# Order of loads, VectorE and ScalarE work at the beginning, the border of the halves and the end of a transformer block

**Profiler page.** How to read it: one execution, slowest core, us unless ns; L and a number is a source line. 1 busy time by engine, 2 the same in 40 slices (tenths; PEclk the granted TensorE clock), 3 DMA queues, 4 the chain that set the end, 5 groups by cost and what they waited for, 6 DMA issues and landing times.

```text
span 2471.8 us, 36379 instructions; the slowest of 8 cores (2465.3 to 2471.8 us)
## 1 busy us (share of the span) xinstructions
PE 2433.4 (98%) x12019; PEld 1140.2 (46%) x12019; DVE 1688.7 (68%) x2177; ACT 997.7 (40%) x1537; POOL 94.2 (4%) x161
## 2 busy tenths in 40 slices
PE   6999999999999999999999999999999999999998
PEld 5444444444444444444444444444444444444444
DVE  6766668757764778777665566686677547777775
ACT  5333457334444444432222234752344444444321
POOL 0000000000011000000000000000000110000000
PEclk9999999999999999999999999999999999999999
DMA  6544247452267564238762221665322862222575
GB/s 209 152 146 154 79 122 166 156 170 86 111 112 143 140 196 151 86 111 310 223 212 95 89 86 69 160 148 171 137 86 98 157 138 91 96 88 102 187 248 162
DMA packets 163396, 348.63 MB, mean 141 GB/s; under 512 B 90674, under 2 KB 123488, under 8 KB 132752
## 3 DMA queue, kind: packets, MB, share of 16 engines
q1 hardware_dynamic: 141152, 190.87, 25.4%
q0 software_dynamic: 22064, 155.45, 21.0%
HBM read 194.24 MB, written 61.87 MB: 104 GB/s over the span
## 4 chain that ended last, share of the span: by engine, by line
PE 94%; DMA 3%; DVE 1%; issue 1%; ACT 1%; SPq 0%; DVEq 0%; ACTq 0%
PE pq L751 48%; PE pb L751 43%; DMA xpre<-x 1%; DMA xbuf<-x 1%; PE pb L869 1%; PE pq L892 1%; PE pb L853 0%; DVE bn L1207 0%; PE pb L907 0%; DMA X<-xop 0%; DMA vT_s<-Vb 0%; DVE bn L1234 0%; DVE wdf L938 0%; ACT raw L1334 0%; ACT xn_b L1518 0%
## 5 line engine op out<-in xcount | busy, mean ns | idle before, releaser
L751 PE MATMUL pq<-X,wdf 128*128 128x512 bf16 x2832 | 633.3, 379 | 1.0 <-DMA X<-xop 1.0
L751 PE MATMUL pb<-X,wdf 128*128 128x512 bf16 x2528 | 569.3, 380 | 1.7 <-ACT snap L1374 1.7
L751 PEld LDWEIGHTS pq<-X,wdf 128*128 128x128 bf16 x2832 | 276.2, 98 | 331.5 <-issue 1.6
L751 PEld LDWEIGHTS pb<-X,wdf 128*128 128x128 bf16 x2528 | 244.9, 98 | 287.5 <-issue 5.9
L962 DVE TENSOR_TENSOR wdf<-raw 128x3072 bf16<-128x3072 bf16 (+2 forms) x182 | 337.9, 1857 | 21.9 <-DMA raw<-wd 6.8
L1334 ACT ACTIVATE raw<-raw,zp_t 128x1024 bf16<-128x1024 bf16 (+2 forms) x240 | 284.2, 1228 | 62.3 <-DVE wdf L938 62.3
L751 PE MATMUL pb<-X,raw 128*128 128x512 bf16 x1200 | 274.5, 379 | 0.6 <-ACT raw L1334 0.6
L938 DVE TENSOR_TENSOR wdf<-raw 128x2048 bf16<-128x2048 bf16 (+2 forms) x182 | 234.5, 1288 | 0.0
L751 PE MATMUL pq<-act,wdf 128*128 128x512 bf16 x1056 | 233.1, 379 | 0.0
L751 PE MATMUL pq<-X,raw 128*128 128x512 bf16 x944 | 214.7, 379 | 0.0
L1374 ACT ACTIVATE snap<-pq 128x512 f32<-128x512 f32 x83 | 49.6, 597 | 409.0 <-PE pq L751 375.5
(11 more groups left out here) (171 smaller groups left out, 2204.3 us busy)
## 6 DMA issues: line engine op xcount, KB each, us to landing
raw<-wg POOLq DMA_DIRECT2D x44, 1024.0 KB, 5.0
raw<-wu POOLq DMA_DIRECT2D x44, 1024.0 KB, 5.0
raw<-wd POOLq DMA_DIRECT2D x16, 1536.0 KB, 6.9
raw<-wd POOLq DMA_DIRECT2D x16, 1280.0 KB, 7.8
raw<-wq SPq DMA_DIRECT2D x16, 1024.0 KB, 6.2
raw<-wk SPq DMA_DIRECT2D x16, 1024.0 KB, 5.5
raw<-wv SPq DMA_DIRECT2D x16, 1024.0 KB, 5.6
raw<-wo SPq DMA_DIRECT2D x16, 1024.0 KB, 6.4
```

Of the source, the lines that this page charges most:

```text
L751: ins = e.matmul(bank_f(un) if bank is None else bank[banks(un)], weights(un, k, j), operand(un, name, j), start=(first and j == 0), stop= ...
```

**Old kernel.**

- median of 3 runs: 2475.65 us (2474.46 to 2679.35)
- the profiled execution: 2473.62 us, span of its slowest core 2471.8 us
- spans of the 8 cores: 2465.3 to 2471.8 us
- TensorE (PE) busy: 2433.4 us, 98%
- VectorE (DVE) busy: 1688.7 us, 68%
- ScalarE (ACT) busy: 997.7 us, 40%
- chain that ended last: PE 94%, DMA 3%, DVE 1%, issue 1%, ACT 1%

**Reference program.**

```python
xn = layernorm(x)                                   # x: 16384 x 2048, f32
q, k, v = xn @ Wq.T, xn @ Wk.T, xn @ Wv.T           # 2048 x 2048 each, 16 heads of 128
q, k = rope(q), rope(k)                             # rotated in the reference
scores = einsum('bshd,bstd->bsht', q, k) / sqrt(128) # over the 16 heads of one row
attn = softmax(scores) applied to v
ffn = qlinear(silu(qlinear(xn, wg)) * qlinear(xn, wu), wd)   # 8-bit weights, 5632 hidden
y = x + attn @ Wo.T + ffn
```

**Patch.** The load of the second early weight goes behind the fourth block of x, not the third. In the first eight blocks VectorE's copies of transposed blocks stand elsewhere between statistics and scales. On ScalarE the square root for the second half's rows goes behind the three snapshots of the unit, and their scaling, in the units of v, behind the exponentials; VectorE's two small operations between them move as well. At the border the differences for the first unit of the second half go to the end of the last unit, and two loads (operand X1A, second weight) go behind the store of the seventh down unit. In the last unit the output is transposed and added in four tiles of 128 x 512 instead of two of 128 x 1024, the first two before the last product.

```diff
+    BT = [PBQ[0], PBQ[1], PBQ[2], pb7]
# SyncE
                 for k in range(8):
                     e.dma_start(xbuf[k][:], dx[128 * k:128 * k + 128, :]).then_inc(s_x[k], 16)
-                    if k in (1, 2):
-                        e.dma_start(ERAW[k - 1][:], DW[0][FIRSTS[k - 1].pr]).then_inc(s_er[k - 1], 16)
+                    if k in (1, 3):
+                        e.dma_start(ERAW[k // 2][:], DW[0][FIRSTS[k // 2].pr]).then_inc(s_er[k // 2], 16)
...
                     load_raw(UNITS[base + PER])
-                    e.wait_ge(p_tp, 2 * i + 2)
-                    load_operand(X1A)
-                    load_raw(UNITS[base + PER + 1])
                 if c + 1 < NCH and k == 7:
                     e.wait_ge(s_y[0], 32 * 4 * (c + 1))
                     load_operand(S2)
+                    load_raw(UNITS[base + PER + 1])
                     e.wait_ge(v_f, 4 * i + 4)
                     load_operand(S1)
                 store_last(UNITS[base + FZ0 + k])
+                if c + 1 < NCH and k == 6:
+                    load_operand(X1A)
# TensorE, unit (the last unit) and after it
             attention(un, 5)
+            if is_last(un):
+                turn_tile(un, 0)
+                turn_tile(un, 1)
...
+        def turn_tile(un, t):
+            e.wait_ge(v_f, 4 * un.i + t + 1)
+            e.wait_ge(v_y, 2 * un.i)
+            for j in range(4):
+                o = t * 512 + j * 128
+                ins = e.transpose(BT[t][:, j * 128:(j + 1) * 128], OT[place(un)][:, o:o + 128], eye_b[:])
+            ins.then_inc(p_tp, 1)
...
             if c + 1 == NCH:
-                transposes(nth(c, PER - 1))
+                turn_tile(nth(c, PER - 1), 2)
+                turn_tile(nth(c, PER - 1), 3)
# VectorE, unit
-            if k == PER - 1 and un.c + 1 < NCH:
-                late = True
...
             inverse(un, 1)
-            if u < 16 and u % 2 == 1:
-                scale_ahead(u // 2)
...
             e.tensor_tensor(s1[:], s4[:], s1[:], ALU.add).then_inc(v_c, 1)
+            if u < 16 and u % 2 == 1:
+                scale_ahead(u // 2)
...
+            if is_last(un):
+                add_tile(un, 0)
+                add_tile(un, 1)
             e.wait_ge(p_prod, 7 * u + 7)
...
+            if k == PER - 1 and un.c + 1 < NCH:
+                diffs(UNITS[u + 1], 0)
+                diffs(UNITS[u + 1], 1)
...
+        def add_tile(un, t):
+            h, b = ((1, 0), (0, 1), (0, 0), (1, 1))[t]
+            rows = view(XR[place(un)], 1024 * h + 128 * b, [[256, 4], [1, 128]])
+            e.wait_ge(s_res[un.op % 2], 16 * (un.i // 2 + 1))
+            e.wait_ge(p_tp, 2 * un.i + t + 1)
+            ins = e.tensor_tensor(rows, BT[t][:, 0:512].rearrange("p (j c) -> p j c", j=4), rows, ALU.add)
+            if t >= 2:
+                ins.then_inc(v_y, 1)
...
                 for i in range(8):
+                    if i == 2:
+                        evict_xnt(1)
                     stats(i)
-                    if i % 2 == 0 and i >= 2:
+                    if i > 2:
                         evict_xnt(i - 1)
                     scale(i)
-                    if i % 2 == 1:
-                        evict_xnt(i - 1)
-                    elif i >= 4:
+                    if i == 1:
+                        evict_xnt(0)
+                    if i % 2 == 0 and i >= 4:
                         evict_early(i // 2 - 2)
...
             if c + 1 == NCH:
-                add_rows(nth(c, PER - 1))
+                add_tile(nth(c, PER - 1), 2)
+                add_tile(nth(c, PER - 1), 3)
# ScalarE, unit
-            if u < 16 and u % 2 == 1:
-                n = 8 + u // 2
-                e.wait_ge(v_agg, n + 1)
-                e.activation(stdt[...], mv2[...], AF.Sqrt, bias=eps_t[:]).then_inc(a_std, 1)
...
+            if u < 16 and u % 2 == 1:
+                n = 8 + u // 2
+                e.wait_ge(v_agg, n + 1)
+                e.activation(stdt[...], mv2[...], AF.Sqrt, bias=eps_t[:]).then_inc(a_std, 1)
...
-            if u < 16 and u % 2 == 1:
-                sl = u // 2 % 4
-                e.wait_ge(v_nmr, 8 + u // 2 + 1)
-                e.activation(xpre_n[:], xpre[:], AF.Identity, bias=nmr[...], scale=rstd[...]).then_inc(a_pn, 1)
+            if un.mat < 2:
+                rows_ahead(u)
             if un.kind == "qkv":
...
                 if un.mat == 2:
                     exponentials(un.c, 4 * un.pr + 2)
                     exponentials(un.c, 4 * un.pr + 3)
+                    rows_ahead(u)
```

More of the change, by code:

```diff
@@ L322, in place, with is_last @@
         return 2 if un.op == 7 else un.op % 2
+    def is_last(un):
+        return un.u == len(UNITS) - 1
     def stage(un):
@@ L1365, in unit @@
             ahead = UNITS[u + 1] if k + 1 < PER and UNITS[u + 1].ct >= 0 else None
-            if u < 16 and u % 2 == 1:
-                n = 8 + u // 2
-                e.wait_ge(v_agg, n + 1)
-                e.activation(stdt[:, n % 4:n % 4 + 1], mv2[:, 2 * (n % 4) + 1:2 * (n % 4) + 2], AF.Sqrt,
-                             bias=eps_t[:]).then_inc(a_std, 1)
             e.wait_ge(p_prod, 7 * u + (2 if first_down(un) else 1))
@@ L1388, in unit @@
                 exponentials(un.c, 4 * un.pr + 1)
+            if u < 16 and u % 2 == 1:
+                n = 8 + u // 2
+                e.wait_ge(v_agg, n + 1)
+                e.activation(stdt[:, n % 4:n % 4 + 1], mv2[:, 2 * (n % 4) + 1:2 * (n % 4) + 2], AF.Sqrt,
+                             bias=eps_t[:]).then_inc(a_std, 1)
             normalize(un, 2)
@@ L1395, in unit @@
                     center(ahead, 1)
-            if u < 16 and u % 2 == 1:
-                sl = u // 2 % 4
-                e.wait_ge(v_nmr, 8 + u // 2 + 1)
-                e.activation(xpre_n[:], xpre[:], AF.Identity, bias=nmr[:, sl:sl + 1],
-                             scale=rstd[:, sl:sl + 1]).then_inc(a_pn, 1)
+            if un.mat < 2:
+                rows_ahead(u)
             if un.kind == "qkv":
@@ L1461, in unit, with rows_ahead @@
                 e.activation(part(st, 3), s1[:], AF.Copy, scale=sdT[:, o1:o1 + 1]).then_inc(a_f, 1)
+        def rows_ahead(u):
+            if u < 16 and u % 2 == 1:
+                sl = u // 2 % 4
+                e.wait_ge(v_nmr, 8 + u // 2 + 1)
+                e.activation(xpre_n[:], xpre[:], AF.Identity, bias=nmr[:, sl:sl + 1],
+                             scale=rstd[:, sl:sl + 1]).then_inc(a_pn, 1)
         def exponentials(c, b):
```

**Forecast.** The prediction took TensorE as the bound, busy for 2433.4 of 2471.8 us. Its terms, 2.5 + 4.4 + 1.0 + 1.4 = 9.3 us, of which it kept 8.7, led to 2466.5 us, range 2462.5 to 2472.0.

**Outcome.** Run time stayed within half a per cent, down by 0.19%.

| | before | after |
|---|---|---|
| median, 15 runs each | 2474.46 us | 2469.6 us |
| ratio of after to before | | 0.9981 (95%: 0.9973 to 0.9989) |
| profiled execution | 2473.62 us | 2471.24 us |
| span of its slowest core | 2471.8 us | 2469.7 us |
| mean span of its 8 cores | 2468.5 us | 2465.3 us |

The account below looks back on a forecast made before the run.

Parts of the forecast that it names:

- only its waits: Whole kernel: TensorE is busy for 2433.4 of 2471.8 us, so only its waits, some 38 us, can be saved.
- the beginning: First blocks of x: VectorE's earlier second copy lets products start near 20.6 instead of 22.9 us; counted 2.5 us.
- the following loop of statistics, scales and transposes keeps its length: Beginning, after the earlier copy: the loop over the next blocks takes as long as before, so 2.5 us are gained.
- The term for the rows: Second half's rows: three snapshots, 1.7 us, and one exponential, 2.7 us, run first on ScalarE; 4.4 us saved.
- behind the scaling of a row block: Second half's rows: one exponential waits behind this scaling; running it first saves 2.7 us.
- The border: Between the halves: TensorE's operand wait goes, since the store freeing its place is queued ahead of two loads; 1.0 us.
- The stall of VectorE that the prediction feared: Border: second weight waits for a store, holding VectorE, rows and TensorE; three 4 us stalls give 2479 us.
- The end: After the last product: four half-width adds take 1.9 us off the tail, eight transposes add 0.5 us; net 1.4 us.
- the prediction's four terms: Beginning 2.5, rows of the second half 4.4, border 1.0 and end 1.4 us; sum 9.3 us.

Follow-up runs that it names:

- the four experiments: Changed kernel with odd blocks' scales ahead of copies (ratio 0.9966), beginning undone (0.9975) or end undone (0.9982); kernel before with only the rows' part (0.9986).

**Why the prediction was right in time and wrong in two of its terms.**

The forecast was 2466.5 us within 2462.5 to 2472.0; the kernel took 2469.6. The direction and the range held; the gain was 4.9 us instead of 8. (The forecast took 8.7 us off a time that it does not name; 2475.65 us, the median it had, would give 2466.95.)

**Main cause of the measured gain.** On ScalarE the work for the second half's rows no longer stands ahead of the snapshots (its copies of partial products) and the exponentials. With that part alone the kernel took 2470.69 us against 2473.51 (ratio 0.9986, 0.9976 to 0.9996). TensorE's wait for one exponential fell from 2.70 to 0.22 us on average over the cores, and its waits for snapshots from 0.55 us to none. The wait for the exponential had a price beyond its length: before the change the granted clock fell after it on seven of the eight cores, and 16 products took 5.0 to 5.3 us instead of 3.6. That is 1.4 us as a mean, and it is gone after the change and with the rows' part alone. It lay in TensorE's busy time, where the prediction saw nothing to save ("only its waits"). One profiled execution shows it, and it is likely not alone: over the runs that the ratios use, 43 of 152 core records of the kernel before show a mean granted clock of 0.998 or less, against 2 of 64 with the rows' part alone and 4 of 112 after the change.

**Main cause of the shortfall: the beginning.** The prediction counted 2.5 us for it, on the step that "the following loop of statistics, scales and transposes keeps its length". This step failed. The early copy did start the first products sooner (TensorE's wait for it fell from 3.16 to 1.09 us), but the change also put VectorE's copy of a transposed block ahead of the scale of the next odd block. VectorE works in order, so the scale waited for TensorE's transposes: from the joining of a block's statistics (the aggregate) to its scale it took 2.02 us instead of some 1.03, and a round of two blocks 10.71 us instead of 9.70. As means over the cores, the statistics of block 3 began 1.4 us earlier after the first transpose; from block 3 to block 5 0.5 us of this was lost, from block 5 to block 7 1.0, and from there to the first full unit another 1.0. TensorE's wait for normalised rows grew by 2.94 us, more than the 2.07 gained. With the scales put back ahead of these copies, and all else as changed, a round took 9.72 us, that wait was 17.26 us as before the change, the first stretch of TensorE fell from 49.64 to 47.15 us, and the kernel took 2465.46 us. So the beginning would have given some 1.4 us (48.55 - 47.15) with the early copy and the loads alone; as changed it cost 1.1. How much of the 1.4 us is the copy's and how much the loads' was not separated. The Trainium skill, "PSUM — Partial Sum Buffer", section "Engine vs sequencer instructions", says that the queues of ScalarE and VectorE are strictly first in, first out; the trace agrees, with VectorE idle for 0.89 us ahead of a copy while the statistics for the scale behind it were ready.

**The term for the rows was mis-sized.** The prediction's 4.4 us were 2.7 for the exponential and 1.7 for snapshots, read from the slowest core. The first is the same on every core and came: 2.48. The second is not: over the 8 cores the snapshots cost 0.55 us on average, and three cores had no such wait. The rows gave 3.0 us by the waits and 2.8 by the medians; the 1.4 us of the clock were in no term. What held the exponential was also read wrongly. The prediction had it "behind the scaling of a row block"; in the trace it ran at 253.74 us, behind the square root, which waited 3.09 us for statistics, and two table loads of 1.28 us, and the scaling followed at 255.85. Square root and scaling were moved together, and no run moved one alone.

**The border held, at about its size.** The prediction's 1.0 us, TensorE's wait for an operand between the halves, was a mean of 0.96 us over the cores, and 0.20 is left. No run had the new border alone, so its worth in time is read from this wait. The stall of VectorE that the prediction feared did not reach TensorE: on the slowest core VectorE waited 1.24 us for the second weight and 6.05 us for the next, while TensorE worked through the whole border.

**The end was wrong.** For four tiles instead of two halves after the last product, the prediction took 1.9 us out of the tail and 0.5 into TensorE's stream, net 1.4. The second number held: the last product began 0.44 us later. VectorE's part came too: its last add ended 3.16 us after the last product instead of 4.94. But the two last stores did not keep their time. The span ended 7.88 us after the last product on average, against 8.38, so 0.50 us left the tail, and 0.50 - 0.44 is about nothing. With the end put back the kernel took 2469.17 us, against 2469.6 with the tiles.

**The sum.** By the traces the prediction's four terms came to: beginning -1.1, rows +3.0, border +0.8, end +0.1, together 2.8 us where it had 9.3. Two things that it did not count nearly cancel. The clock gave back some 1.2 us as a mean, an estimate: the 1.4 before less some 2 us on core 3 after the change, shared out over eight cores. The waits for centred weights and for transposed v took 1.5 (1.42 us before, 2.93 after). The mean span of the cores in the two profiled executions fell by 3.2. These waits were 1.97, 2.32, 1.63 and 1.53 us in the four experiments; whether the change has a part in them was not settled. Core 3 shows how the slowest core comes about: it was the slowest after the change, 4.4 us above the mean, with a wait of 4.8 us for a centred weight and the lower clock after it. The median time, that of the slowest core of each run, fell by 4.9, with an interval that begins at 2.7; what the slowest core gained beyond the mean stays open. So the range held in part by luck: with the 2.8 us of its four terms the time would have been 2471.7, just inside the range's end of 2472.0, and the other 2.1 us came from outside them.

**What to carry to other kernels.**

When an engine that works in order gets an operation earlier, ask what that operation waits for, and what then stands behind it: here a copy that waits for TensorE went ahead of a scale that TensorE waits for, and a round of two blocks grew from 9.7 to 10.7 us. Check an opening gain against the period of the loop that follows it, since the loop hands it back. Size a wait by its mean over the cores: a wait of 1.7 us on the slowest core was 0.55 on average. Look at the granted clock behind a wait as well: here a wait of 2.7 us cost 1.7 more on six of eight cores and 1.4 on a seventh, and it is counted as busy time.

**What the runs showed of the hardware.**

TensorE's granted clock can fall after a wait. Before the change it did so on seven of eight cores after a wait of 2.7 us: 16 products of 128x512 took 5.0 to 5.3 us, with a granted clock of 0.50 (1.2 GHz) from 256.5 to 257.5 us on core 5. On core 2 a wait of the same length left it at 1.00, and the products took 3.6 us. After a wait of 4.8 us on core 3 after the change eight products took 3.57 us instead of 1.89.

The last two stores, of 512 KB each, were steady before the change and with the end put back: from the last product to the end of the span 8.34 to 8.44 us on all 8 cores. With the tiles it was 6.86 to 8.85 us. SyncE's last wait was 2.6 us on each core before; after the change it was 2.9 or 3.0 us on six cores and 4.6 and 4.8 on two. On four of those six the issue of one store took 1.07 to 1.66 us where the median is 0.38. SyncE's waits for the landing at the end, core 6 after the change:

```profile
SPq L661 <- DMA y<-xres: 4.8, 1, 4.8
```

The two cores that showed neither ended 6.9 us after the last product and kept the gain of an earlier store; on the others, at 7.66 to 8.85 us, it was lost in part or wholly. What lengthens a store was not tried.
